# Adding the queries to the transposed row maxima on VectorE instead of in the bank

### What does this kernel compute?

```python
q, k, v = (qkv[0], qkv[1], qkv[2])          # 16 heads of width 8, 512 positions
energy = jnp.einsum('nhqd,nhkd->nhqk', q, k)
attention = jax.nn.softmax(energy / jnp.sqrt(jnp.float32(hd)), axis=-1)
out = jnp.einsum('nhqk,nhkd->nhqd', attention, v)
```

### What was edited?

The identity product that put the queries into bank 7 is removed, and the four transposing products no longer add to it. The reader of bank 7 is no longer a copy on ACT behind the exponentials of step 2, 6, 10 or 14, second half, but an addition of the queries on VectorE, behind the row maxima of the next half step. The loading of the next queries into `qp` waits for that addition.

```diff
+            def maxima_in(b, g):            # VectorE
+                dve.wait_ge(m["qpm_ps"], b * G + g + 1)
+                if b * G + g >= 2:
+
+                    dve.wait_ge(m["st_ps"], (b * G + g - 1) * T * GH)
+                dve.tensor_tensor(qpm[:, g % 2, :], bank[7][:, :], qp[:, g, :], ALU.add).then_inc(m["qpm_ready"], 1)
...
                     if s + LEAD < STEPS or prepare:
                         maxima(i, s + LEAD, half)
+                    if at in ((3, 0), (7, 0), (11, 0)):
+                        maxima_in(i, s // T + 1)
+                    if at == (15, 0) and prepare:
+                        maxima_in(i + 1, 0)
...
             for k in range(LEAD):
                 for half in range(2):
                     maxima(0, k, half)
+                if k == T - 1:
+                    maxima_in(0, 0)
...
-            def maxima_in(b, g):            # ACT
-                act_e.wait_ge(m["qpm_ps"], b * G + g + 1)
-                copy(qpm[:, g % 2, :], bank[7][:, :]).then_inc(m["qpm_ready"], 1)
...
-                    if at in ((2, 1), (6, 1), (10, 1)):
-                        maxima_in(i, s // T + 1)
-                    if at == (14, 1) and prepare:
-                        maxima_in(i + 1, 0)
...
-            maxima_in(0, 0)
...
                 if b:
-                    pool.wait_ge(m["qpm_ps"], (b - 1) * G + g + 1)
+                    pool.wait_ge(m["qpm_ready"], (b - 1) * G + g + 1)
...
-                pe.matmul(bank[7][:, :], identr[:, :], qp[:, g, :], start=True, stop=False)
                 for t in range(T):
                     last = pe.matmul(bank[7][:, t * P:(t + 1) * P], mpad[g % 2][:, t, :, :].rearrange("p h c -> p (h c)"), identr[:, :],
-                                     start=False, stop=t == T - 1)
+                                     start=True, stop=True)
                 last.then_inc(m["qpm_ps"], 1)
                 side_used("qpm_ready", b * G + g + 1)
```

### What did one profiled run look like?

One profiled execution on the slowest core, in us unless ns is written; L12 is line 12 of the kernel. 1 busy time (PEld: TensorE's weight loads), 2 busy tenths in 40 slices (PEclk: granted clock), 3 DMA queues, 4 the chain that ended last, 5 costly groups with the idle time before them and its releaser, 6 DMA issues.

```text
span 994.6 us, 16504 instructions
## 1 busy us (share of the span) xinstructions
PE 879.9 (88%) x4850; PEld 580.8 (58%) x4850; DVE 708.2 (71%) x1808; ACT 585.6 (59%) x1266; POOL 475.5 (48%) x615
## 2 busy tenths in 40 slices
PE   4777777599998899999999999989999999999970
PEld 2344544488887455555555555546555547888860
DVE  3799896557465778788797887877978845555642
ACT  4777655345443176766767676666776775544420
POOL 1457766753275233435565565245352322226675
PEclk9887877599999799999999999999999999999995
DMA  8988000233346424253533434225262102334552
GB/s 298 400 324 295 24 14 23 84 98 105 99 120 214 155 75 167 66 171 116 156 116 99 160 109 157 97 70 184 85 191 96 65 1 64 87 104 128 136 138 79
DMA packets 92837, 128.62 MB, mean 129 GB/s; under 512 B 10768, under 2 KB 63376, under 8 KB 88336
## 3 DMA queue, kind: packets, MB, share of 16 engines
q1 hardware_dynamic: 74480, 68.22, 21.6%
q0 software_dynamic: 17408, 58.74, 18.5%
q10 hardware_dynamic: 864, 0.60, 0.2%
HBM read 71.94 MB, written 59.77 MB: 132 GB/s over the span
## 4 chain that ended last, share of the span: by engine, by line
PE 65%; DVE 14%; POOL 7%; DMA 4%; issue 4%; ACT 3%; SPq 2%; POOLq 0%; DVEq 0%; ACTq 0%
PE banks L1633 12%; PE banks L1665 12%; PE banks L1653 10%; PE banks L1586 5%; POOL ybuf L1201 5%; DVE mpad_odd L748 3%; PE banks L1366 3%; PE banks L1561 3%; PE banks L1560 3%; PE banks L1562 3%; PE banks L1572 3%; DMA res<-in_x 2%; PE banks L1372 2%; PE banks L1725 1%; DMA ys<-yrow 1%
## 5 line engine op out<-in xcount | busy, mean ns | idle before, releaser
L1037 ACT ACTIVATE wstage<-banks 128x512 f32<-128x512 f32 x512 | 275.8, 598 | 115.6 <-PE banks L1653 113.7
L1633 PE MATMUL banks<-room 128*128 128x512 f32 x512 | 230.8, 458 | 9.0 <-DVE mpad_odd L748 5.5
L1653 PE MATMUL banks<-qpm,room 128*128 128x512 f32 x512 | 201.4, 397 | 0.6 <-ACT wstage L1037 0.6
L748 DVE TENSOR_REDUCE mpad_even<-banks 128x1 fp32r<-128x512 f32 x256 | 163.5, 685 | 45.0 <-PE banks L1633 43.1
L748 DVE TENSOR_REDUCE mpad_odd<-banks 128x1 fp32r<-128x512 f32 x256 | 163.2, 684 | 27.4 <-PE banks L1633 26.0
L1201 POOL DMA_INDIRECT ybuf<-ys,yslots x128 | 122.3, 955 | 96.4 <-DMA ys<-yrow 55.1
L1633 PEld LDWEIGHTS banks<-room 128*128 128x128 f32 x512 | 98.3, 192 | 111.7 <-DVE mpad_odd L748 52.7
L1665 PE MATMUL banks<-wstage 128*32 128x512 f32 x1024 | 137.4, 609 | 0.0
L1184 POOL DMA_INDIRECT xs<-xn_ff,slots x96 | 94.4, 983 | 61.0 <-DVE slots L475 33.5
L716 DVE TENSOR_TENSOR prod<-banks,gel 128x512 f32<-128x512 f32 x84 | 57.9, 689 | 86.8 <-ACT gel L1006 86.3
L1006 ACT ACTIVATE gel<-banks 128x512 f32<-128x512 f32 x84 | 50.3, 599 | 100.5 <-PE banks L1562 100.4
(11 more groups left out here) (177 smaller groups left out, 1397.3 us busy)
## 6 DMA issues: line engine op xcount, KB each, us to landing
room<-kd POOLq DMA_DIRECT2D x32, 1024.0 KB, 5.2
xs<-yrow SPq DMA_DIRECT2D x9, 2048.0 KB, 14.7
xin<-xs SPq DMA_DIRECT2D x168, 64.0 KB
ys<-yrow SPq DMA_DIRECT2D x42, 256.0 KB, 2.3
room<-qd POOLq DMA_DIRECT2D x32, 256.0 KB, 4.7
qd<-qh SPq DMA_DIRECT2D x16, 256.0 KB, 2.9
kd<-kh SPq DMA_DIRECT2D x16, 256.0 KB, 3.4
res<-in_x SPq DMA_DIRECT2D x8, 256.0 KB, 5.9
```

The source lines that it names most:

```text
L748: dve.tensor_reduce(mpad[group % 2][:, at % T, hh, ONE:ONE + 1], scored[:, :], AX.X, ALU.max, negate=True).then_inc(m["sc_max"], 1)
L1037: act_e.activation(eb[:, n % EBUFS, h * S:(h + 1) * S], bank[KEY_BANKS[key % 3]][:, :], ACT.Exp, scale=SCALE_B).then_inc(m["st_exp"], 1)
L1633: pe.matmul(bank[SCORE_BANKS[n % 3]][:, :], qp[:, g, t * P:(t + 1) * P], kp[:, hh, g, :], start=True, stop=True).then_inc(m["sc_ps"], 1)
L1653: pe.matmul(bank[KEY_BANKS[n % 3]][:, :], kp[:, hh, g, t * P:(t + 1) * P], qpm[:, g % 2, :], start=True, stop=True).then_inc(m["st_ps"], 1)
```

### How long did it take before?

| what | value |
|---|---|
| median time | 995.13 us |
| profiled execution: time, span | 996.5 us, 994.6 us |
| TensorE products, busy share of the span | 88% |
| VectorE, ACT, GpSimd, busy share | 71%, 59%, 48% |
| heads stage, first score to last | about 327 to 804 us |
| stretch 470 to 570 us: products, VectorE, ACT busy | 99.71, 81.75, 70.59 us |
| granted TensorE clock in that stretch | 1.00 of full speed |
| chain that ended last: TensorE, VectorE, ACT | 65%, 14%, 3% |
| identity products of `max_rows` (L1640) | 32 |

### What was predicted before the run?

TensorE was taken to set the pace in the heads stage, through when it may issue its next product. A 10.2 us loss at the bank less 2.8 us won gave about 7.5 us slower: 1002.5 us, range 993 to 1009 us.

### What happened to the run time?

New time over old: 1.0123, so slower.

The kernel became slower: 1007.49 us (1003.47 to 1009.46) against 995.12 us, a ratio of 1.0123 with a 95% interval of 1.009 to 1.0156.

What follows compares the result with a forecast made beforehand.

Steps and rivals of the forecast that it cites:

- The bank: Heads stage, shared bank 7: three users wait for VectorE's addition in each of seven batches, 7 x 1.45 = 10.2 us lost.
- The first place: Queries' projection: the addition would end at 477.18 against a start at 476.79; net loss about 0.2 us per batch.
- The second: Values' projection: addition ends at 493.69 against a start at 492.95; nothing moves earlier, loss about 0.75 us per batch.
- the third place: The logits: loss taken as the mean of the queries' and values' projections, 0.5 us per batch.
- The groups without a user behind them: The other 11 groups, no other bank user in that half step: each wins 0.25 us, 2.8 us in all.
- The other side: TensorE's waits at the bank absorbed by its idle time: up to 8.0 us faster, about 987 us; over 0.2% faster 0.14.

### Why was the prediction right in sign and range, and too low by 5 us?

**Main cause.** The kernel is slower because the addition stands behind two more row maxima in VectorE's program, and two other programs wait for it: TensorE, for the shared bank, and GpSimd, for the queries that it is about to overwrite. Moving only the addition one half step forward, with the same work for VectorE, brought the kernel from 1007.5 to 989.9 us, a ratio to the kernel before of 0.9974 (0.9944 to 1.0003).

**The bank.** The prediction said that three users of the bank in each batch (the projection of the queries, that of the values, and the logits) would wait for the addition, at 0.2, 0.75 and 0.5 us net, 10.2 us in all. The waits are in the trace after. The first place cost 0.11 to 0.13 us in each batch. The second cost 0.72 to 0.82 us in six batches, and 0.13 us in the first, where no statistics of an earlier batch hold VectorE up. The third cost 0.70 us in three batches and about 0.12 us in three; in the last batch it won 0.24 us. Together they cost 7.6 us (0.83 + 4.58 + 2.21). The size of the third place was taken as a mean of the other two, and it is not the bank's alone: with the addition left in its place and only GpSimd's load moved, the 0.70 us of the three batches fell to 0.12 us.

**The step that failed.** The sum ended with the bank: it did not follow the one changed line in GpSimd's program, by which the load of the next queries waits for the addition. Before, that load waited 0.62 us, and the normalisation ended 1.37 us before TensorE needed it; after, the load waited 2.64 us. GpSimd runs its program in order, so the normalisation behind that load, which makes the rows for TensorE's transposes in step 10, was late (finished 5.06 us later than before at the same place of the batch, while TensorE was only 3.83 us later there), and TensorE's stretch up to the transposes in step 10 grew by 4.8 us over the batches. With the load moved behind the normalisation TensorE no longer waited for it, and the kernel took 1001.3 us; with the bank freed early and only GpSimd's loads held back about as long, it took 1000.8 us instead of 989.9 us. GpSimd's wait alone is thus enough to lose about 10 us (10.9 us by the medians, 9.5 us in the heads stage of the traces), and the bank's wait hides part of it.

**The groups without a user behind them.** The prediction credited the 11 groups that have no other user of the bank in the same half step with 0.25 us each, 2.8 us; all else in the heads stage won only 1.2 us. At step 14 five of seven batches won 0.06 us or less, where the product removed alone, with the copy left on ACT, won 0.20 to 0.26 us in those. There the addition on VectorE takes back what the product gave. The timelines show how in one of these batches, the first line before the change, the others after it (PEld is TensorE's weight load):

```profile
523.51 2.48 DVE L748 TENSOR_REDUCE mpad_odd<-banks 128x1 fp32r<-128x512 f32 x4 [0.35 <-PE banks L1633]
...
527.02 0.68 DVE L756 TENSOR_TENSOR qpm<-banks,room 128x512 fp32r<-128x512 f32 x1
...
528.11 2.47 DVE L748 TENSOR_REDUCE mpad_odd<-banks 128x1 fp32r<-128x512 f32 x4
...
528.84 0.19 PEld L1637 LDWEIGHTS banks<-room 128*128 128x128 f32 x1 [0.36 <-DVE mpad_odd L748]
```

Before, the row maxima waited 0.35 us for TensorE's scores. After, VectorE goes from the addition through three small operations to the maxima without such a pause, and it is a score that waits, for the maxima.

**The sum.** 7.6 - 1.2 + 4.8 is 11.2 us against the 7.5 us forecast: the bank was put too high by 2.6 us, the gain too high by 1.6 us, and GpSimd's 4.8 us were left out. The errors partly cancel, so that the forecast came this near, and that 1007.5 us still lies within its range of 993 to 1009 us, is in part luck.

**The other side.** It was said that TensorE's waits might be absorbed by idle time and up to 8.0 us be won. They were not: after the change TensorE idles 14.4 us in front of the transposes and the three users of the bank. The 8.0 us were too high as well: with the identity product removed alone, and the copy left on ACT, the kernel took 988.4 us, 0.53% less than before (0.3 to 0.8%), or 0.17 us for each of the 32.

### What carries over to other kernels?

When the reader of a shared buffer moves to another engine, look first at where in that engine's program it lands, and list everybody who waits for it: each of them now waits for all that stands ahead of it. A changed wait on an engine with slack is not free either, because whatever stands behind it in that engine's order is delayed with it; compare the slack at its next consumer (1.37 us here) with what the wait grew by (from 0.62 to 2.64 us here). The busy sums told nothing of this: 22 us of additions on VectorE cost about 2 us at one place (the heads stage won 4.4 us with them, and 6.5 us with the product removed alone) and belonged to a loss of 12 us half a step later.

### What did the runs show of the hardware?

VectorE's combining step, which adds an expert's rows to the residual (two inputs in SBUF, 128x128), took 0.34 us alone, 0.60 us for a pair of them. A pair took 1.77 us when it overlapped GpSimd's two-input operations on 128x512, of 1.03 us each, although the two worked on different batches; this is in the kernel with GpSimd's load moved behind the normalisation. The Trainium skill (SBUF — State Buffer, Who interferes with whom) says that a VectorE instruction with two SBUF inputs contends with a GpSimd instruction that reads SBUF, and that the port pair which the two share is an exclusive lock. The trace agrees with it: each of the pair ended 0.15 us after the GpSimd operation that it overlapped, as if it had waited for the whole of it, and the pair after the change did the same. The length of the GpSimd operation alone does not do it: in the kernel before, one of 1.0 us on 128x4 left the pair beside it at 0.60 us. So an edit that moves GpSimd's work in time can also move which of VectorE's instructions are long.
